# Row sums of six batches moved behind the last second product on TensorE

## The chip, the cores and the metric

The kernel runs on one core of a Trainium2 chip. The metric is the device time of one execution in microseconds, the median of several runs. TensorE does the matmuls, VectorE, ScalarE and GpSimd the elementwise work, SyncE issues most of the transfers. All engines run their own instruction streams in order and wait for each other by semaphores.

## The reference

One decoder layer on `x` of 8 batches x 256 tokens x 512: an attention, a gated long convolution, and a mixture of experts with 12 experts of which each token takes 3. The change touches only the end of the last part:

```python
out = jnp.zeros_like(x)
for e in range(E):
    ...
    h = jax.nn.relu(jnp.einsum('bsh,hi->bsi', x, w1[e]) + b1[e])
    h = jnp.einsum('bsi,ih->bsh', h, w2[e]) + b2[e]
    out = out + mask[..., None].astype(x.dtype) * (w_e * h)
pooled = out.mean(axis=1)
phi = jax.nn.sigmoid(jax.nn.relu(pooled @ Wp1 + bp1) @ Wp2 + bp2)
phi_mask = (phi > 0.7).astype(out.dtype)[:, :, None]
return out * (1.0 - phi_mask * 0.8)
```

So each batch needs the mean of `out` over its 256 tokens, from it a gate of one number per batch, and then every row of `out` is scaled by its batch's gate and added to the residual.

## The kernel before, in words

The token rows are sorted by expert into 59 tiles of 128 rows (`NTILE = 59`). For each tile the function `experts` runs a first product (128 x 512 by 512 x 1280, L1961 to L1966), the activation, ten transposes (`h_t`, L1974) and a second product (L1984 to L1988, in `ps_y`). Every float32 operand is split into a high and a low part: `hh` and `hl` are the two parts of the hidden values, `w_hi` and `w_lo` those of the weights. The second product is 20 matmuls with `hh` (ten with `w_hi`, ten with `w_lo`), then ten with `hl`. ScalarE writes `hh` (L1896); GpSimd writes `hl` (L1809) after it. ScalarE evacuates the result and scales it (`y`, L1902), the expert's bias is added (for the last tile by VectorE, L1757), and GpSimd scatters the tile's rows by an indirect transfer that adds into `acc` in memory (L1834).

The closing stage works on `acc`, 16 tiles of 128 tokens, two to a batch. Its order of work:

- SyncE, in `@block.sync`, loads all of `acc` early, once 57 tiles have been added, in four transfers of two batches each (L1665, semaphores `early_in`). The last two tiles (`LATE = 2`) are missing from these rows. GpSimd's scatter of the tile before the last waits for all four of them, and GpSimd's work on `hl` of the last tile is queued behind it.
- VectorE adds the two tiles of each batch (L1751) and counts `paired` up.
- TensorE sums the 128 rows of each batch's pair: four matmuls with a column of ones (`pool_early(b)`, L1995), into `ps_pool`. In `tile`, for the last tile, the sums of the first `POOL_FIRST` batches stand between the transposes and the second product; the loop behind all tiles has the sums of the others.
- TensorE then sums the rows of the last two tiles by batch, from `y` itself (`pool_late`, L2003), ScalarE copies the early sums (L1925), VectorE adds them up (L1764), and TensorE runs the gate's two small products (`gate_of`, L2011 and L2016), with ScalarE and VectorE between them (L1928 to L1777).
- Apart from that, SyncE waits for the last scatter and loads `acc` again, complete, in eight transfers of one batch (L1670, 512 KB each).
- VectorE needs the gate and these loads for its 16 closing operations (L1782), two to a batch; after each two SyncE issues a store of a batch to `out` (L1674, 512 KB). The end of the last store ends the program.

What decides how many sums stand ahead of the second product is one constant and the two loops that use it:

```python
for b in range(POOL_FIRST):
    pool_early(b)
...
for b in range(POOL_FIRST, B):
    last = pool_early(b)
last.then_inc(gate_pe, 1)
```

Of the kernel before, what the change touches and what calls it, by code (L numbers as in the profile page):

```python
# [71 lines left out]
X2_PARTS = 2  # L72
NCONST = C_TRASH + 1
LATE = 2
POOL_FIRST = 6


def view(ap, off, dims):
# [1460 lines left out]
def experts(nc, cst, w_hi, w_lo, stage, stage_in, split_done, wcat, b2, b2_sb, b2_in, b2_ready, b1_sb, xnd, x2d, x2,  # L1539
# [10 lines left out]
    with ExitStack() as ctx:  # L1550
# [383 lines left out]
        def _(pe):  # L1934
# [57 lines left out]
            def pool_early(b):  # L1992
                pe.wait_ge(paired, b + 3)
                for k in range(KD):
                    last = nc.tensor.matmul(ps_pool[:, k * B + b:k * B + b + 1], early(b)[:, 0, k * P:(k + 1) * P],  # L1995
                                            ones, start=True, stop=True)
                return last
# [21 lines left out]
            def tile(i, j, par, w1_next, x_next):  # L2019
# [3 lines left out]
                else:  # L2023
                    pe.wait_ge(paired, 2)
                    for b in range(POOL_FIRST):
                        pool_early(b)
# [13 lines left out]

            for b in range(POOL_FIRST, B):
                last = pool_early(b)
# [139 lines left out]
```

## Time and profile before

| what | value |
|---|---|
| median of three runs | 1473.56 us (1473.38 to 1476.54) |
| span of the profiled execution | 1471.8 us |
| TensorE, matmuls | 1362.8 us busy, 93% of the span |
| mean granted TensorE clock | 0.955 of full speed |
| DMA over the span | 152.42 MB, mean 104 GB/s |

The span goes from the first to the last instruction of the one execution that was profiled; the time of that execution itself is not given, the timed runs are 1.6 to 4.7 us above its span. Times in the rows are microseconds from the start of the span. The granted clock is a share of 2.4 GHz: 1.00 is that, 0.50 is 1.2 GHz, and a mean between the two in a window means that the clock changed within it. PEld is TensorE's weight load, which stands ahead of each matmul. A row of the timeline has the start, the duration, engine, line, operation, tiles and count, and in brackets the idle time ahead of it with what ended it. A row of windows has the stretch, its length, the busy time of each engine with the number of instructions, the clock, the DMA share and the rate.

### The profile page before, as it was taken

How to read it: one execution, taken by the hardware profiler on the slowest of the kernel's cores; microseconds unless marked ns; L12 is line 12 of the kernel's file. 1: busy time of each engine (PE TensorE's matmuls, PEld its weight loads, DVE VectorE, ACT ScalarE, POOL GpSimd, SP SyncE). 2: the span in 40 equal slices, each digit the busy share in tenths (PEclk: the TensorE clock that was granted, in tenths of full speed). 3: DMA queues.
4: the chain of work that ended last, by engine and by line, in shares of the span. 5: the costliest groups of instructions: out<-in, count | busy, mean ns of one | idle time of the engine just before them, and what ended most of it. 6: DMA issues, size and time to landing. Idle time of an engine off the chain costs nothing.

```text
span 1471.8 us, 27775 instructions
## 1 busy us (share of the span) xinstructions
PE 1362.8 (93%) x7868; PEld 1136.4 (77%) x7869; DVE 827.3 (56%) x1197; ACT 698.6 (47%) x1878; POOL 845.1 (57%) x955
## 2 busy tenths in 40 slices
PE   5999998799998279999999999999999999999993
PEld 4777776577776268888888888888888888888883
DVE  7788887499998884746174444647443453000013
ACT  3657666154555225444454444445444454444530
POOL 0456545254564067767577676777767777565640
PEclk9999998899998579999999999999999999999985
DMA  7000000163334435545254444446444443251246
GB/s 272 1 1 0 0 0 27 49 213 100 105 112 150 152 107 131 139 123 143 60 156 112 107 100 121 120 116 163 103 117 93 128 114 79 37 155 36 33 132 235
DMA packets 77576, 152.42 MB, mean 104 GB/s; under 512 B 9120, under 2 KB 13728, under 8 KB 77024
## 3 DMA queue, kind: packets, MB, share of 16 engines
q1 hardware_dynamic: 62496, 115.09, 25.0%
q0 software_dynamic: 14320, 35.40, 12.3%
q10 hardware_dynamic: 720, 1.44, 0.3%
q8 instruction: 21, 0.34, 0.1%
q14 instruction: 19, 0.16, 0.0%
HBM read 119.31 MB, written 32.59 MB: 103 GB/s over the span
## 4 chain that ended last, share of the span: by engine, by line
PE 62%; DMA 2%; DVE 0%; SPq 0%; issue 0%; ACT 0%; DVEq 0%; POOL 0%; POOLq 0%
PE ps_h L1961 9%; PE ps_h L1962 9%; PE ps_h L1966 9%; PE ps_y L1984 9%; PE ps_y L1985 9%; PE ps_y L1988 9%; PE ps_td L1974 4%; PE ps_xd L1946 2%; DMA w_lo<-acc 1%; DMA xg<-xnd,gidx 0%; PE ps_xd L1995 0%; DMA acc<-y,si 0%; SPq L1670 0%; DVE w_lo L1751 0%; DVE w_lo L1782 0%
## 5 line engine op out<-in xcount | busy, mean ns | idle before, releaser
L1961 PE MATMUL ps_h<-w_hi,xh 128*128 x708 | 249.5, 363 | 1.4 <-ACT xh L1877 1.4
L1962 PE MATMUL ps_h<-w_lo,xh 128*128 x708 | 244.2, 356 | 0.0
L1984 PE MATMUL ps_y<-w_hi,hh 128*128 x590 | 237.1, 402 | 0.0
L1985 PE MATMUL ps_y<-w_lo,hh 128*128 x590 | 231.4, 392 | 0.0
L1686 DVE TENSOR_TENSOR w_lo<-stage,w_hi 128x512 f32 x220 | 214.5, 975 | 28.6 <-DVE w_hi L1684 2.9
L1819 POOL TENSOR_TENSOR y<-y,b_sb 128x512 f32<-128x512 f32 x58 | 81.9, 1411 | 209.0 <-ACT y L1902 209.0
L1809 POOL TENSOR_TENSOR hl<-h,hh 128x1280 fp32r<-128x1280 f32 x59 | 182.8, 3098 | 16.9 <-ACT hh L1896 16.5
L1883 ACT ACTIVATE h<-ps_h 128x512 f32<-128x512 f32 x177 | 80.6, 528 | 199.7 <-POOL hl L1809 190.8
L1902 ACT ACTIVATE y<-ps_y,wt 128x512 f32<-128x512 f32 x59 | 40.6, 689 | 274.8 <-PE ps_y L1988 274.8
L1966 PE MATMUL ps_h<-w_hi,xl 128*128 x708 | 164.9, 355 | 0.0
L1892 ACT ACTIVATE h<-ps_td,b_now 128x128 f32<-128x128 f32 x590 | 159.2, 394 | 3.9 <-PE ps_td L1974 1.2
L1961 PEld LDWEIGHTS ps_h<-w_hi,xh 128*128 128x128 f32 x708 | 134.2, 190 | 21.7 <-issue 2.1
L1962 PEld LDWEIGHTS ps_h<-w_lo,xh 128*128 128x128 f32 x708 | 134.6, 190 | 19.2
L1684 DVE CAST w_hi<-stage 128x512 f32 x220 | 141.8, 645 | 6.0 <-DMA stage<-in_wcat 5.3
L1988 PE MATMUL ps_y<-w_hi,hl 128*128 x590 | 143.5, 389 | 0.0
L1727 DVE TENSOR_TENSOR tick<-cst 128x1 f32<-128x1 f32 x11 | 3.4, 313 | 242.3 <-PE ps_h L1966 242.3
L1966 PEld LDWEIGHTS ps_h<-w_hi,xl 128*128 128x128 f32 x708 | 121.8, 190 | 18.6
L1984 PEld LDWEIGHTS ps_y<-w_hi,hh 128*128 128x128 f32 x590 | 111.9, 190 | 22.1
L1985 PEld LDWEIGHTS ps_y<-w_lo,hh 128*128 128x128 f32 x590 | 112.0, 190 | 21.6
L1988 PEld LDWEIGHTS ps_y<-w_hi,hl 128*128 128x128 f32 x590 | 110.7, 188 | 23.0
L1834 POOL DMA_INDIRECT acc<-y,si x59 | 100.5, 1703 | 28.3 <-issue 14.6
L1805 POOL TENSOR_TENSOR xl<-xf,xh 128x512 fp32r<-128x512 f32 x59 | 77.8, 1319 | 39.3 <-ACT xh L1877 38.6
(256 smaller groups left out, 2570.7 us busy)
## 6 DMA issues: line engine op xcount, KB each, us to landing
stage<-in_wcat SPq DMA_DIRECT2D x220, 256.0 KB
front<-in_ctx_rev SPq DMA_DIRECT2D x32, 192.0 KB, 2.4
w_lo<-in_wcat SPq DMA_DIRECT2D x4, 1280.0 KB, 12.1
acc<-added_c POOLq DMA_DIRECT2D x1, 4352.0 KB, 17.4
front<-kpad SPq DMA_DIRECT2D x16, 256.0 KB, 3.5
toe<-kpad SPq DMA_DIRECT2D x16, 256.0 KB, 3.6
x2d<-xs SPq DMA_DIRECT2D x16, 256.0 KB, 2.4
xnd<-xn_c SPq DMA_DIRECT2D x16, 256.0 KB, 2.0
```

The lines of the kernel that those rows point to most:

```text
L1684: nc.vector.tensor_copy(hi, stage[:, c % NSTAGE]).then_inc(w_rounded, 1)
L1686: nc.vector.tensor_tensor(lo, stage[:, c % NSTAGE], hi.bitcast(F32), ALU.subtract).then_inc(split_done, 1)
L1809: nc.gpsimd.tensor_tensor(hl[:], h[:], hh[:].bitcast(F32), ALU.subtract).then_inc(hl_ready, 1)
L1819: nc.gpsimd.tensor_tensor(y[:, par], y[:, par], view(b2_sb[:], (e % 2) * D, [[1, D]]), ALU.add)\
L1834: pool.indirect_dma_start(acc, bass.IndirectOffsetOnAxis(ap=si[:, par:par + 1], axis=0), y[:, par], None, compute_op=ALU.add).then_inc(add ...
L1892: last = nc.scalar.activation(h[:, k * P:(k + 1) * P], ps_t[:, k // 4, (k % 4) * P:(k % 4 + 1) * P], ACT.Relu, bias=b1_now[:, k:k + 1])
L1961: nc.tensor.matmul(out, x_hi, part(w_hi, e, k * FF + lo, hi - lo), start=(k == 0), stop=False)
L1962: nc.tensor.matmul(out, x_hi, part(w_lo, e, k * FF + lo, hi - lo), start=False, stop=False)
L1966: last = nc.tensor.matmul(out, xl[:, k * P:(k + 1) * P], part(w_hi, e, k * FF + lo, hi - lo), start=False, stop=(k == KD - 1))
L1984: nc.tensor.matmul(ps_y[:], h_hi, part(w_hi, e, KD * FF + k * D, D), start=(k == 0), stop=False)
L1985: nc.tensor.matmul(ps_y[:], h_hi, part(w_lo, e, KD * FF + k * D, D), start=False, stop=False)
L1988: last = nc.tensor.matmul(ps_y[:], hl[:, k * P:(k + 1) * P], part(w_hi, e, KD * FF + k * D, D), start=False, stop=(k == KF - 1))
```

## The change

One constant goes from 6 to 2. With it the row sums of batches 2 to 5 stand behind the last second product, together with those of 6 and 7, and only those of batches 0 and 1 stand ahead of it. No instruction is added or taken away, and no other engine's program changes.

```diff
 NCONST = C_TRASH + 1
 LATE = 2
-POOL_FIRST = 6
+POOL_FIRST = 2
```

## Rows read from the trace of the kernel before

**Rows 1.** The page: span, and shares of the chain that ended last, by engine.

```profile
span 1471.8 us, 27775 instructions
...
PE 62%; DMA 2%; DVE 0%; SPq 0%; issue 0%; ACT 0%; DVEq 0%; POOL 0%; POOLq 0%
```

**Rows 2.** The chain that ended last, in order of time: start, us, what.

```profile
1424.51 5.98 PE ps_xd L1995 x32
...
1431.13 0.43 PE ps_y L1985
...
1436.38 0.23 PE ps_y L1984
...
1437.75 2.28 PE ps_y L1988 x10
...
1442.45 4.72 DMA acc<-y,si
...
1450.70 10.37 DMA w_lo<-acc
```

**Rows 3.** Timeline of TensorE's weight loads around the last second product.

```profile
1422.51 4.48 PEld L1995 LDWEIGHTS ps_xd<-cst,w_lo 128*128 128x128 f32 x32
1426.87 3.53 PEld L1995 LDWEIGHTS ps_xd<-cst,w_hi 128*128 128x128 f32 x16
1430.29 0.33 PEld L1984 LDWEIGHTS ps_y<-w_hi,hh 128*128 128x128 f32 x1
...
1437.37 2.23 PEld L1988 LDWEIGHTS ps_y<-w_hi,hl 128*128 128x128 f32 x10
1439.63 1.98 PEld L1995 LDWEIGHTS ps_xd<-cst,w_hi 128*128 128x128 f32 x16
1441.53 2.46 PEld L2003 LDWEIGHTS ps_h<-xf,y 128*128 128x128 f32 x16
1444.43 0.29 PEld L2011 LDWEIGHTS ps_td<-xf,w_lo 128*128 128x128 f32 x1 [0.45 <-DVE xf L1764]
```

**Rows 4.** Timeline of VectorE, ScalarE, GpSimd and SyncE's queue in the closing stage.

```profile
1420.63 1.29 DVE L1751 TENSOR_TENSOR w_lo<-w_lo 128x512 f32<-128x512 f32 x2 [15.80 <-DMA w_lo<-acc]
...
1425.60 1.27 ACT L1896 ACTIVATE hh<-h 128x1280 fp32r<-128x1280 f32 x1
...
1430.49 3.50 POOL L1809 TENSOR_TENSOR hl<-h,hh 128x1280 fp32r<-128x1280 f32 x1
...
1450.96 5.39 DVE L1782 SCALAR_TENSOR_TENSOR w_lo<-w_lo,xf,w_hi 128x512 f32<-128x512 f32 x8
...
1461.10 1.42 DVE L1782 SCALAR_TENSOR_TENSOR w_lo<-w_lo,xf,w_hi 128x512 f32<-128x512 f32 x2 [0.42 <-DMA w_lo<-acc]
...
1462.54 0.37 SPq L1674 DMA_DIRECT2D out<-w_lo  x1
```

**Rows 5.** Windows of the closing stage.

```profile
1425.50:1426.00 0.50, 0.50 (x5) 0.50 (x4) 0.23 (x1) 0.47 (x2) 0.00 (x0) 0.65 1.04 406
...
1435.50:1436.00 0.50, 0.50 (x3) 0.36 (x3) 0.00 (x0) 0.00 (x0) 0.00 (x0) 0.61 0.00 0
...
1442.50:1443.00 0.50, 0.50 (x5) 0.50 (x5) 0.19 (x1) 0.00 (x0) 0.50 (x1) 0.71 0.00 0
1443.00:1448.50 5.50, 4.66 (x22) 4.47 (x21) 0.19 (x1) 0.43 (x2) 1.01 (x1) 0.50 0.43 51
1449.10:1456.60 7.50, 0.46 (x3) 0.36 (x2) 6.34 (x13) 0.21 (x1) 0.00 (x0) 0.50 1.05 401
1461.00:1470.50 9.50, 0.00 (x0) 0.00 (x0) 1.42 (x2) 0.00 (x0) 0.00 (x0) 0.50 1.05 406
```

**Rows 6.** Issue to landing: a 256 KB store, the 512 KB loads (L1670), the closing stores (L1674).

```profile
x2d<-xs SPq DMA_DIRECT2D x16, 256.0 KB, 2.4
...
DMA to landing us min/median/max: 3.6/6.8/10.4
...
DMA to landing us min/median/max: 8.8/9.7/10.0
```

## The prediction

> **What bounds the kernel now.** I read four views: the page first, then the chain that ended last, then the timeline of the last 50 us engine by engine, and last the same stretch in windows with the granted clock and the DMA rate.
>
> The page says that TensorE holds 62% of the chain that ended last and no other engine more than 2% [rows 1]. So a saving anywhere else is hidden, except at the very end, where TensorE has nothing more to do and one transfer follows another. The change lies there.
>
> The chain in order of time [rows 2] shows the stage. The reader should see three things. First, just before the last second product stands a piece of 5.98 us of L1995: the row sums of the batches (each matmul in float32 leaves two records, so 4 matmuls of a batch leave 8; the 32 records in this piece are batches 2 to 5). The second product, L1984 on, starts when they are through. Second, after the product comes the scatter of the last tile, 1442.45 to 1447.17, and only then the eight loads of the sums. Third, the chain then runs in transfers: the last load is under way until 1461.07.
>
> The windows say what kind of an end that is: the DMA engines move 401 GB/s from 1449.1 to 1456.6 and 406 GB/s from 1461.0 to 1470.5 [rows 5]. 4.19 MB of loads and 4.19 MB of stores go through one after the other, and the last of eight stores, issued at 1462.54, needs at least 8.8 us to land, because others are before it [rows 4, 6]. So the end hangs on the start of the loads; the gate, which lets VectorE start its 16 closing operations at 1450.96 [rows 4], has some slack. How much is the question of this case, since the change moves work from before the product to a place before the gate.
>
> **What the change takes from the front.** The sums of batches 2 to 5 leave the place ahead of the product. Those of 0 and 1 stay: 16 records, for which VectorE's inputs are there at 1421.92 [rows 4], run from 1422.51 at the full clock. At that clock 16 records take 1.90 us (1439.63 to 1441.53 [rows 3]), so they end at 1424.4. What is late next is hh: ScalarE writes it until 1426.87 [rows 4]. With 0.05 us for the handover (an estimate; VectorE's last operation ends at 1462.52 and the store is issued at 1462.54, which would be 0.02) the product's first weight load moves from 1430.29 to 1426.92, by 3.37 us.
>
> The 20 matmuls with hh take 7.08 us before (1430.29 to 1437.37 [rows 3]): at first 0.43 us each, later 0.23 [rows 2]. Taken over, they end at 1434.00. The last ten need hl, which GpSimd has ready at 1430.49 + 3.50 = 1433.99 [rows 4]; it starts hl behind the scatter of the tile before, which waits for the batch loads, so this doesn't move. With the handover the ten start at 1434.04 instead of 1437.37. **That is 3.33 us earlier**, and however fast the product were, it can't be more: hl is the wall behind it. The scatter of the last tile and the loads move with it, 3.33 us.
>
> The 7.08 us hang on the clock. In the half us from 1435.5 the mean granted clock is 0.61, so the rise from 1.2 to 2.4 GHz comes at about 1435.9, 5.6 us after the product started [rows 5]. I take the same 5.6 us. If the rise kept its moment instead, 1435.9, all 20 would run slowly (rival 2).
>
> The Trainium skill, page "TensorE: Matmul & The Clock Gate", section "Why this matters for your kernels", advises against idle gaps on TensorE between bursts of matmuls, since an idle stretch sends the clock back to half. That speaks against this change, which opens a gap from 1424.4 to 1426.92. By the row the fall is paid already: the mean clock is 0.65 from 1425.5 to 1426.0, a fall at about 1425.65, though the engine was busy with sums without a pause [rows 5]; so the gap adds nothing to the sum here, where by the rule alone one would charge the product's slow start to the change, 7.08 less 20 x 0.228, or 2.5 us.
>
> **What the change puts behind the product.** 48 records stand there instead of 16, and pooling of the last two tiles (L2003) and the gate (L2011) are queued behind them on TensorE. Their price depends on the clock again. At 2.4 GHz a record takes 1.90 / 16 = 0.119 us, at 1.2 GHz 3.53 / 16 = 0.2205 us (1426.87 on [rows 3]). Both times that such sums follow dense work the clock falls about 3.1 us later: 1425.65 after 1422.51, and 0.71 from 1442.5, that is 1442.7 after 1439.63 [rows 3, 5]. So, from 1436.30 (1439.63 less 3.33): 3.1 us with 26 records at the full clock, then 22 at 0.2205, 4.85 us, to 1444.25. The 16 records of L2003 at the low clock: 3.53 us, and 0.44 from their last weight load (1441.53 + 2.46 = 1443.99) to the first of L2011 at 1444.43 [rows 3]. L2011 starts at 1448.22, **3.79 us later than before**. From there nothing changes: the clock was at 0.50 there before too [rows 5]. VectorE's closing operations start at 1450.96 + 3.79 = 1454.75.
>
> **The end.** There are now two limits. (a) The transfers: 1471.8 - 3.33 = 1468.5. (b) The gate: 16 operations at 5.39 / 8 = 0.674 us, 10.78 us [rows 4], none waiting, since the loads, alone on the engines, are through about 10.4 us after their first byte (4.19 MB at 401 to 406 GB/s), near 1456.2. The last ends at 1465.53 and its store is issued at 1465.55. No backlog is before it: a store of 512 KB takes 1.29 us at 406 GB/s and one comes each 1.35 us. How long a lone store of 512 KB takes to land is not in the trace. From below: 2.4 us, a store of half the size [rows 6]; from above 3.6, the quickest load of this size [rows 6]. The smaller store with its missing 256 KB at 406 GB/s gives 3.05; I take 3.3, between it and the load. Landing to the end of the span took 0.46 (1462.54 + 8.8 to 1471.8). So 1465.55 + 3.3 + 0.46 = **1469.3**. The later limit is the gate: **2.5 us less than the span of 1471.8**. Ends: 2.2 less with 3.6, and 3.3 less with 2.4, where (a) takes over.
>
> The sum is made against the profiled span; the three timed runs lie 1.6 to 4.7 us above it and their median, 1473.56, is what I subtract from: 1473.56 - 2.5 = 1471.1.
>
> Edits at no price: SyncE's waits, VectorE's adds of pairs and the scatter of the tile before keep their order and count. The sums' ScalarE copy (L1925) moves behind 48 records, but VectorE needs it only behind L2003, which comes later on TensorE; its cover is 1.76 us of L2003's first half.
>
> **Rivals.**
>
> 1. *The gate doesn't come later.* If the clock stayed up under the sums, 48 records would take 5.7 us and L2003 1.9, L2011 would start at 1444.35, as before, and the transfers alone would set the end: 3.3 us less, 1470.2. So would a landing at the low end. Against it stand the two falls under exactly such sums [rows 5]; the trace has no case where they held the clock.
>
> 2. *The clock rises when it did, not 5.6 us after the product starts.* Then 20 matmuls at 0.43 end at 1435.45, the first of the ten with hl at 1435.9, nine more at 0.228, and the sums start at 1437.93, only 1.70 earlier. L2011 comes at 1437.93 + 3.1 + 4.85 + 3.53 + 0.44 = 1449.85, VectorE's closing operations 6.53 later at 1456.38, and the end another 14.56 later (10.78 + 0.02 + 3.3 + 0.46) at 1470.9: 0.9 us less, 1472.7. For it: one rise alone is shown here, and nothing in these rows says that the product set its moment. The Trainium skill, same page, Part 1 ("The HAM clock gate"), says that the gate's observation runs free and doesn't restart with the kernel's work; by that the rise could come sooner or later after the start in any execution, and the profile here can't show it.
>
> 3. *Slower: the clock doesn't rise in the last product at all.* Thirty matmuls at 0.427 end at 1439.7, 48 records at 0.2205 at 1450.3, L2011 starts at 1454.3, the end is 1454.3 + 6.53 + 14.56 = 1475.4: 3.6 us more, 1477.1. It needs the gap of 2.5 us to do what the sums in that place didn't. It decides once L2011 starts after 1471.8 - 14.56 - 6.53 = 1450.7, 6.3 us later than now. Against it: before the change too the product started at 0.50 and dense matmuls raised the clock.
>
> **How the numbers follow.** About 0.2% (2.95 us) is what a measurement of this kernel can tell from no change. Forecast (2.2 to 3.3 us less): 0.60, of which 0.08 lies beyond 2.95. Rival 1: 0.18, beyond it too. Rival 2: 0.14, within. Rival 3: 0.04. Left for a wait that I don't see: 0.04, half of it slower. Faster 0.26, same 0.68, slower 0.06. The forecast's own range is 1470.2 to 1471.4; down to 1469.8 the range takes in rival 1 with the loads a little quicker alone, and up to 1473.3 rival 2 and a change that gives nothing.
>
> **What the profile after would show.** L1984's first weight load about 3.4 us earlier against the end of hh, with some 2.5 us of idle TensorE ahead of it; L1988 right behind the end of hl, TensorE waiting for GpSimd by no more than 0.1 us or so; the eight loads 3.3 us earlier; L1995 with 48 records behind L1988 in about 8 us and a clock that falls in their midst; VectorE's first L1782 almost 4 us later, with no waits for loads between the 16; DMA at a low share for a moment before the first store, and stores that land in 3 to 4 us, not 9. Wrong would be: a product that starts late or stays slow (the front's gain is then smaller), stores that are still queued behind each other at the end (the transfers are the limit, rival 1), or a first L1782 after 1457.3 (the change costs time).

## The result, and the profile after

The changed kernel took 1467.76 us, median of five runs (1466.01 to 1470.35), the kernel before 1473.38 us in its five. The ratio is 0.9963 with a 95% interval of 0.9951 to 0.9974: 5.6 us less, where 2.5 were forecast, and 2.0 us below the low end of the range. The profiled execution tells another size: its span is 1468.6 us against 1471.8, 3.2 us less. In every run on record the time is 1.7 to 1.9 us above the span, so the profiled executions are those of 1473.56 and 1470.35 us, and the second is the slowest of its five. Most of what follows is about these two numbers, 5.6 and 3.2.

First the closing stage. The timeline of TensorE's weight loads in the changed kernel, which answers to [rows 3]:

```profile
1422.62 1.86 PEld L1995 LDWEIGHTS ps_xd<-cst,w_lo 128*128 128x128 f32 x16
1427.24 0.28 PEld L1984 LDWEIGHTS ps_y<-w_hi,hh 128*128 128x128 f32 x1 [2.75 <-issue]
...
1434.21 2.23 PEld L1988 LDWEIGHTS ps_y<-w_hi,hl 128*128 128x128 f32 x10
1436.48 1.98 PEld L1995 LDWEIGHTS ps_xd<-cst,w_lo 128*128 128x128 f32 x16
1438.38 5.94 PEld L1995 LDWEIGHTS ps_xd<-cst,w_hi 128*128 128x128 f32 x32
1444.19 3.53 PEld L2003 LDWEIGHTS ps_h<-xf,y 128*128 128x128 f32 x16
1448.18 3.48 PEld L2011 LDWEIGHTS ps_td<-xf,w_lo 128*128 128x128 f32 x16 [0.45 <-DVE xf L1764]
```

The 48 records of sums stand behind L1988 now, and L2011 starts at 1448.18, where the forecast had 1448.22. The timelines of the other engines, against [rows 4]:

```profile
1425.70 1.27 ACT L1896 ACTIVATE hh<-h 128x1280 fp32r<-128x1280 f32 x1
...
1430.62 3.53 POOL L1809 TENSOR_TENSOR hl<-h,hh 128x1280 fp32r<-128x1280 f32 x1
...
1454.69 10.69 DVE L1782 SCALAR_TENSOR_TENSOR w_lo<-w_lo,xf,w_hi 128x512 f32<-128x512 f32 x16
...
1444.08 3.98 SPq L1670 DMA_DIRECT2D w_lo<-acc  x8
...
1456.13 9.65 SPq L1674 DMA_DIRECT2D out<-w_lo  x8
```

hh ends at 1426.97, 0.10 us later than in the trace before, so up to here both executions ran alike. hl is ready at 1434.15, and the ten matmuls with hl start at 1434.21, with no idle time of TensorE before them: the 20 matmuls with hh end just when hl does, as the forecast had it (1434.00 and 1433.99). VectorE's 16 closing operations run without a gap in 10.69 us. Last, the time the closing stores take to land, and four windows, against [rows 5, 6]:

```profile
DMA to landing us min/median/max: 2.7/2.8/2.8
...
1425.50:1426.00 0.50, 0.00 (x0) 0.00 (x0) 0.14 (x1) 0.47 (x2) 0.00 (x0) 0.82 1.03 401
...
1432.00:1433.00 1.00, 1.00 (x4) 0.76 (x4) 0.00 (x0) 0.00 (x0) 1.00 (x1) 0.67 1.01 96
...
1439.00:1440.00 1.00, 1.00 (x9) 1.00 (x9) 0.00 (x0) 0.00 (x0) 0.71 (x1) 0.74 0.00 0
...
1456.00:1457.00 1.00, 0.00 (x0) 0.00 (x0) 1.00 (x3) 0.00 (x0) 0.00 (x0) 0.50 0.16 57
```

Stores land in 2.8 us instead of 8.8 or more; the clock falls at about 1425.8, as it did at 1425.65 before; it rises at about 1432.7, 5.4 us after the product's start, and falls again at about 1439.5, 3.0 us after the sums begin; the transfers stand nearly still from 1456 to 1457, between the last load and the first store.

So in the traces the stage is 3.3 us shorter. From the end of hh to the end of the span it was 1471.8 - 1426.87 = 44.93 us and is 1468.6 - 1426.97 = 41.63 us. This stretch is the measure for the experiments, because each trace gives it by itself.

### The profile page after: what moved, and what is told of

Same layout as the page of the kernel before. It is cut to its first block, busy times and chain, and to the rows that moved or that the text cites. A ratio compares the mean times of both kernels' runs of the same rounds, so it can differ in the third digit from the quotient of the medians.

```text
span 1468.6 us, 27775 instructions
## 1 busy us (share of the span) xinstructions
PE 1363.1 (93%) x7868; PEld 1136.8 (77%) x7869; DVE 825.4 (56%) x1197; ACT 697.5 (47%) x1878; POOL 843.4 (57%) x955
## 4 chain that ended last, share of the span: by engine, by line
PE 63%; DVE 1%; DMA 0%; issue 0%; ACT 0%; DVEq 0%; POOL 0%
PE ps_h L1961 9%; PE ps_y L1984 9%; PE ps_h L1962 9%; PE ps_h L1966 9%; PE ps_y L1985 9%; PE ps_y L1988 9%; PE ps_td L1974 4%; PE ps_xd L1946 2%; DVE w_lo L1782 1%; PE ps_xd L1995 1%; DMA xg<-xnd,gidx 0%; PE ps_td L2011 0%; PE ps_h L2003 0%; PE ps_td L2016 0%; DVEq L1550 0%
## 5 line engine op out<-in xcount | busy, mean ns | idle before, releaser
L1984 PE MATMUL ps_y<-w_hi,hh 128*128 x590 | 237.1, 402 | 2.7 <-issue 2.7
L1686 DVE TENSOR_TENSOR w_lo<-stage,w_hi 128x512 f32 x220 | 209.7, 953 | 28.6 <-DVE w_hi L1684 2.9
L1988 PE MATMUL ps_y<-w_hi,hl 128*128 x590 | 143.6, 389 | 0.0
L1984 PEld LDWEIGHTS ps_y<-w_hi,hh 128*128 128x128 f32 x590 | 111.9, 190 | 24.8 <-issue 2.8
L1988 PEld LDWEIGHTS ps_y<-w_hi,hl 128*128 128x128 f32 x590 | 110.8, 188 | 23.0
```

Source lines behind the costliest of these rows:

```text
L1686: nc.vector.tensor_tensor(lo, stage[:, c % NSTAGE], hi.bitcast(F32), ALU.subtract).then_inc(split_done, 1)
L1984: nc.tensor.matmul(ps_y[:], h_hi, part(w_hi, e, KD * FF + k * D, D), start=(k == 0), stop=False)
L1988: last = nc.tensor.matmul(ps_y[:], hl[:, k * P:(k + 1) * P], part(w_hi, e, KD * FF + k * D, D), start=False, stop=(k == KF - 1))
```

## The experiments

All traces in one table. b_again is the kernel before once more, a_again and a_third are the changed kernel once more, and the others are told below. Times are us after the end of hh in the same trace; the stretch runs from there to the end of the span.

| kernel | hh ends | span | L1984 starts | L1988 starts | loads issued | first L1782 | stretch |
|---|---|---|---|---|---|---|---|
| before | 1426.87 | 1471.8 | 3.42 | 10.50 | 20.32 | 24.09 | 44.93 |
| b_again | 1428.24 | 1473.1 | 3.45 | 10.49 | 20.35 | 24.12 | 44.86 |
| changed | 1426.97 | 1468.6 | 0.27 | 7.24 | 17.11 | 27.72 | 41.63 |
| a_again | 1426.37 | 1468.0 | 0.26 | 7.24 | 17.03 | 27.75 | 41.63 |
| a_third | 1420.71 | 1462.4 | 0.26 | 7.17 | 16.95 | 27.76 | 41.69 |
| start_late | 1423.75 | 1468.5 | 3.42 | 10.50 | 20.49 | 30.87 | 44.75 |
| drop_mid | 1425.61 | 1467.1 | 0.26 | 7.37 | 16.93 | 20.99 | 41.49 |
| pf4 | 1426.82 | 1468.5 | 0.26 | 7.21 | 17.00 | 24.34 | 41.68 |
| pf0 | 1426.44 | 1471.4 | 0.26 | 7.25 | 17.04 | 31.09 | 44.96 |
| hl_first | 1424.70 | 1467.4 | 0.29 | 7.25 | 17.30 | 27.77 | 42.70 |
| hl_again | 1425.34 | 1467.0 | 0.26 | 7.25 | 17.21 | 27.76 | 41.66 |
| warm | 1425.23 | 1466.7 | 0.26 | 7.26 | 17.03 | 27.58 | 41.47 |
| warm_hl | 1424.52 | 1462.9 | 0.26 | 4.70 | 14.53 | 22.85 | 38.38 |

**a_again, a_third and b_again: where 5.6 us come from.** Both kernels once more, unedited.

> The changed kernel once more, timed in five rounds, with a new trace. Theory A (the closing stage is as in the two traces, 3.2 us shorter, and the rest of the measured 5.6 us is scatter of the executions ahead of that stage): ratio 0.997 to 0.9985 this time; in the new trace the stretch from the end of hh (L1896) to the end of the span is again 41.6 us to within 0.5 us, and hh ends at another moment than 1426.97. Theory B (the moments of the clock within the closing stage differ from execution to execution, and the profiled one was an unlucky one for the changed kernel): ratio 0.995 to 0.997 again; in the new trace hh ends within 0.5 us of 1426.97 and the stretch behind it is 1.5 us or more shorter, with the rise and the falls of the clock elsewhere.

> The kernel before against itself, for the scatter. Both theories: ratio 1.000 within 0.1%. Theory A: its new trace has 44.9 us from the end of hh to the end of the span to within 0.5 us, wherever hh ends. Theory B: that stretch differs by 1 us or more from 44.9, the clock's rise in the last product at another moment than 5.6 us after its start.

> The changed kernel for the third time, to settle its ratio. Theory A (closing stage 3.27 us shorter in every execution, 44.9 to 41.6 from the end of hh to the end of the span; all scatter arises in the attention before 265 us): ratio 0.9978 within its interval, stretch 41.6. If the change also shortens something ahead of the stage, the ratio is 0.9965 or less once more, and hh ends before 1425 in this trace.

Measured: a_again 1468.77 us (12 runs) against 1473.13 (35 runs), ratio 0.9972, interval 0.9962 to 0.9983; a_third 1469.66 (12 runs) against 1472.37 (17 runs), 0.9982, interval 0.9972 to 0.9993; b_again 0.9998, interval 0.9986 to 1.0010. The stretch is 41.63 and 41.69 in the new traces, 44.86 in that of b_again. Theory B falls: in these five traces the stretch of a kernel repeats to 0.1 us. What moves is the moment at which hh ends, from 1420.71 to 1428.24. One kernel further down, hl_first, has a stretch that differed by 1.0 us between its two traces, so 0.1 us isn't assured for a single one.

Rows of two lines in three traces say where that arises. Each has the least, median and greatest duration in ns, then the first and the last start in us: L798, the attention's last product, and L1974, the transposes of all tiles. First b_again:

```profile
L798 PE MATMUL bank<-pT,vv x512: 272/273/423, 50.0 to 264.7; 90*32 90x128 f32 x171
...
L1974 PE MATMUL ps_td<-cst,h x590: 270/272/326, 537.5 to 1423.9; 128*128 128x128 f32 x197
```

Then start_late:

```profile
L798 PE MATMUL bank<-pT,vv x512: 270/273/298, 47.5 to 260.3; 90*32 90x128 f32 x171
...
L1974 PE MATMUL ps_td<-cst,h x590: 270/272/324, 533.0 to 1419.4; 128*128 128x128 f32 x197
```

And a_third:

```profile
L798 PE MATMUL bank<-pT,vv x512: 269/273/298, 47.2 to 259.4; 90*32 90x128 f32 x171
...
L1974 PE MATMUL ps_td<-cst,h x590: 270/272/327, 530.0 to 1416.3; 128*128 128x128 f32 x197
```

The attention ends at 264.7, 260.3 and 259.4. Between the first and the last transposes of the experts lie 886.4, 886.4 and 886.3 us. Of a_third's 7.5 us on b_again, 5.3 are there at the attention's end, so not all of it as expected, and 2.2 more by 540 us; the rest of the program up to there adds nothing. In all thirteen traces the first and the last transposes lie 886.3 or 886.4 us apart. Windows of the attention's start show what goes with it. First b_again, then start_late:

```profile
20.00:40.00 20.00, 13.95 (x82) 10.11 (x81) 14.93 (x31) 8.44 (x32) 0.70 (x1) 0.74 0.48 176
```

```profile
20.00:40.00 20.00, 14.11 (x91) 10.72 (x90) 16.22 (x34) 10.18 (x41) 0.70 (x1) 0.91 0.49 180
```

The mean granted clock there is 0.74 in the one and 0.91 in the other, and by 50 us the later one is 2.5 us behind (L798's first start). Of the thirteen traces b_again alone has 0.74, and its hh ends last; a_third and start_late alone have 0.91, and theirs end first; the other ten have 0.83, with hh between 1424.5 and 1427.0. That the clock is the cause, or the whole of this scatter, isn't shown: a_third and start_late have the same 0.91 and lie 3.0 us apart.

So a stretch that is 3.27 us shorter in every trace is 0.9978 of 1473, and the ratios 0.9963, 0.9972 and 0.9982 scatter about it. The first interval, of five runs each, doesn't hold 0.9978; the two longer series do. Over all runs on record the changed kernel has a mean of 1468.85 us (29 runs) and the kernel before 1472.81 (78 runs): 3.96 us less, with a 95% interval of about 3.1 to 4.8, which holds 3.27. A gain of up to some 1.5 us ahead of the stage isn't excluded by these runs, but nothing that runs there was changed, and none was isolated. That the rest of the 5.6 us is scatter is thus argued from the longer series and not shown run by run.

**start_late: is it the start of the product?** The sums stay behind, and the product waits for VectorE's last pair sum.

```diff
                     for b in range(POOL_FIRST):
                         pool_early(b)
+                    pe.wait_ge(paired, 2 + B)
```

> The changed kernel, in which the last second product also waits for VectorE's last pair sum, though no sum stands ahead of it: the late start of before, with the sums behind the product. If the gain comes from the earlier start of the product (forecast), it goes: product about 2.5 us later than in the changed kernel, hl no longer in its way, first L1782 and span 2.5 us later, ratio about 0.9995 to 1.001. If what helps is to have the sums out of the way as such, whatever the start, or something ahead of the stage, the ratio stays below 0.998.

Ratio 0.9999, interval 0.9989 to 1.0008, stretch 44.75 us, first L1782 3.15 us later than in the changed kernel. The wait cost 3.2 us rather than the 2.5 of the expectation: VectorE's last sum ends 2.33 us after hh, and TensorE starts 1.09 us after that, for which the trace shows no reason. With the late start the whole gain is gone, so the gain is that of the start, and the sums behind the product bring nothing by themselves.

**drop_mid, pf4 and pf0: what the sums cost where they stand now.** drop_mid leaves out the sums of batches 2 to 5, so that the gates of these batches come out of incomplete sums; the other two move the constant.

```diff
-            for b in range(POOL_FIRST, B):
+            for b in range(6, B):
```

```diff
-POOL_FIRST = 2
+POOL_FIRST = 4
```

```diff
-POOL_FIRST = 2
+POOL_FIRST = 0
```

> The changed kernel without the sums of batches 2 to 5 (their gates come out of other numbers): the start is early and only 16 records stand behind the product, as before. Forecast (gate is the later limit by about 1 us): first L1782 some 6 us earlier than in the changed kernel, end set by the transfers, 0.7 to 1.2 us less than the changed kernel. Rival 1 (the transfers were the limit anyway): no difference to the changed kernel. If the sums behind the product cost all of their 7.5 us at the end: 5 us less.

> Four batches ahead of the last second product instead of two, 32 records behind it instead of 48. The sums of 2 and 3 find their pairs ready 2.3 and 1.8 us before hh ends and fit before it. If the transfers are the limit of the changed kernel and the gate just meets it: product starts as early as in the changed kernel, first L1782 3.5 us sooner after hh (27.7 to 24.2), and the stretch from hh to the end is 41.5, 0.1 less. If the gate is the later limit by about 1 us (forecast): 40.6 or less.

> No sums ahead of the product, 64 records behind it. hl stays the wall, so the product ends as in the changed kernel; 16 more records at 0.2205 us put L2011 and the first L1782 3.5 us later. If the gate is the limit or just meets it: stretch from hh to the end 45.0 us, as long as in the kernel before. If the transfers were the limit with slack: less than 44.

drop_mid: first L1782 6.7 us sooner, stretch 41.49, only 0.14 us less than the changed kernel, where 0.7 to 1.2 were expected; ratio to the kernel before 0.9971, interval 0.9960 to 0.9982. pf4: first L1782 3.4 us sooner, stretch 41.68, no less. pf0: first L1782 3.4 us later, stretch 44.96, 3.3 us more. The last two are one trace each. Taken together they show both limits of the stage. With fewer sums behind, the gate comes sooner and nothing is gained, since the transfers set the end. With more, the end follows the gate one for one. The changed kernel stands where the two meet, and not, as forecast, with the gate behind by 0.8 us. The landing times of the closing stores show it too; here pf4, where VectorE is 3.4 us sooner and the stores queue behind the loads:

```profile
DMA to landing us min/median/max: 6.0/6.2/6.3
```

and pf0's gate, later than in the changed kernel by the 16 records:

```profile
1457.53 10.69 DVE L1782 SCALAR_TENSOR_TENSOR w_lo<-w_lo,xf,w_hi 128x512 f32<-128x512 f32 x16
```

**hl_first, hl_again, warm and warm_hl: the wall behind the product.** hl_first and hl_again (the same kernel) put GpSimd's hl of the last tile ahead of the scatter of the tile before:

```diff
                         .then_inc(y_ready, 1)
+                if isinstance(i, int) and i == NTILE - LATE:
+                    pool.wait_ge(y_ready, i + 2)
+                    h_lo(NTILE - 1)
                 pool.wait_ge(si_ready, i + 1)
...
             def tile(i, par, gather_next=True, x_next=True, later=True):
-                h_lo(i)
+                if not (isinstance(i, int) and i == NTILE - 1):
+                    h_lo(i)
```

warm fills the gap ahead of the product with twelve matmuls that nothing reads; warm_hl has both edits:

```diff
+            def keep_up(e, n):
+                for k in range(n):
+                    nc.tensor.matmul(ps_h[:, 0, 0:D], xh[:, 0:P], part(w_hi, e, KD * FF, D), start=True, stop=True)
...
+                    e = expert_of(i)
                     for b in range(POOL_FIRST):
+                        keep_up(e, 4)
                         pool_early(b)
+                    keep_up(e, 4)
```

> The changed kernel with GpSimd's hl of the last tile ahead of the scatter of the tile before, which waits for the batch loads. hl is then ready some 3.1 us after hh instead of 7.2. If hl is the wall (forecast): only where the 20 matmuls with hh end sooner than hl; with the clock rising 5.3 to 5.6 us after their start they take 7.0 us, and the stretch gets no more than 0.2 us shorter. If hl delays the product in earnest: 1 us or more.

> The order with hl first, once more: the first trace had the product and the gate where the changed kernel has them (+7.25, +27.77 us after hh), but lone stores that took 3.8 to 3.9 us to land instead of 2.7 to 2.8, and a stretch of 42.7 us. If that belongs to one execution: landing 2.8, stretch 41.6 to 41.8. If it belongs to the order: 3.8 and 42.7 again.

> The changed kernel with twelve additional matmuls of 512 columns, into a bank that nothing reads, between the transposes, the two sums and the last product, so that the gap is dense work. If dense work keeps the clock at 2.4 GHz: no fall near 1.2 us before the end of hh, the 20 matmuls with hh take 4.6 us instead of 7.0. If hl is the wall behind them (forecast): the ten with hl still start 7.2 us after hh, the loads 17.1 us after it, and the stretch from hh to the end stays 41.5 to 41.9. If hl isn't the wall: the stretch is 2 us or more shorter. If the clock falls all the same: 7.0 us for the 20, stretch 41.6.

> The same twelve matmuls, and hl of the last tile ahead of the scatter of the tile before. Both walls, the slow clock and hl, are moved: 20 matmuls in 4.6 us from 0.3 to 0.4 us after hh, hl ready by 3.1 us after it, the ten with hl start at +5.0 instead of +7.2, loads and gate 2.2 us sooner, stretch 39.4 us (40.4 if the late landing of the first trace with hl moved belongs to that order), ratio to the kernel before about 0.996. If only one of the two were needed, this and one of the single edits would give the same.

hl_first: the product isn't sooner (7.25 us after hh), as expected, but the stretch came out 1.0 us longer, with stores that landed in 3.8 to 3.9 us. The repeat has 2.8 and 41.66: that microsecond belonged to one execution, and what caused it stays open.

warm: the clock stays at 1.00 until 12.5 us after hh, the 20 matmuls end 2.6 us sooner, and TensorE then waits for hl by just as much. The ten with hl in warm, from the timeline of weight loads:

```profile
1432.49 2.14 PEld L1988 LDWEIGHTS ps_y<-w_hi,hl 128*128 128x128 f32 x10 [2.61 <-POOL hl L1809]
```

Stretch 41.47: faster matmuls alone gain 0.2 us at most. Nor does hl alone gain: in hl_first and hl_again hl is ready 3.05 us after hh, and the ten matmuls with hl start 7.25 us after it all the same, since the 20 matmuls ahead of them take that long at the low clock. In warm_hl both are moved:

```profile
1424.66 2.95 POOL L1809 TENSOR_TENSOR hl<-h,hh 128x1280 fp32r<-128x1280 f32 x1 [3.09 <-ACT hh L1900]
...
1429.22 2.23 PEld L1992 LDWEIGHTS ps_y<-w_hi,hl 128*128 128x128 f32 x10
1431.49 1.98 PEld L1999 LDWEIGHTS ps_xd<-cst,w_lo 128*128 128x128 f32 x16
1433.39 3.65 PEld L1999 LDWEIGHTS ps_xd<-cst,w_hi 128*128 128x128 f32 x32
```

and a window of it, for the clock:

```profile
1437.00:1438.00 1.00, 1.00 (x7) 1.00 (x7) 0.00 (x0) 0.20 (x1) 0.00 (x0) 0.53 0.74 135
```

The ten with hl (L1992 in this kernel) start 4.70 us after hh, and the stretch is 38.38 us, 3.25 less than in the changed kernel. That is 1.0 us better than expected: the sums ran longer at the full clock, 3.65 us for the last 32 records instead of 5.94, so that the gate came 4.9 us sooner; the loads were issued 2.6 us sooner, and the end came 23.85 us after that instead of 24.5. Its stores take 4.4 to 4.8 us to land, so they queue, and the transfers are the limit; from 10 to 13 us after the loads are issued they run at 408 GB/s, where the kernel before has 283. Ratio to the kernel before 0.9952, interval 0.9938 to 0.9965: 1466.04 us against 1473.22, the best version here. The stretch is from one trace.

## Why the prediction was right and wrong

Right, by its own steps:

- *The front.* hh ends, the product starts, hl is ready when its turn comes: L1988 starts 3.26 us sooner after hh (10.50 to 7.24), forecast 3.33. hl is a wall, as warm shows with 2.61 us of waiting, but not the only one: hl_first and hl_again, with hl early, start L1988 at 7.25, so the low clock holds it at the same place. The handover from hh to the product took 0.26 to 0.29 us in place of the estimated 0.05, in every kernel in which the product waited for hh; what it consists of stays open.
- *The clock.* It rose 5.4 us after the product's start (5.6 assumed) and fell 3.0 us into the sums (3.1 assumed). Rival 2 didn't come: the rise moved with the product. Nor did rival 3: the product started at the low clock, and the clock rose under it. But neither delay is a rule. The rise was seen for two starts of the product only, about 0.3 and 3.4 us after hh. And in warm_hl, where the sums begin 7.0 us after hh, the clock falls 5.6 us into them, at 1437.06; that is 12.5 us after hh, as in the changed kernel.
- *The sums behind.* L2011 3.65 us later after hh (17.56 to 21.21 us), forecast 3.79; the first L1782 at 27.72 us, from 24.09.

On the rule of the Trainium skill, page "TensorE: Matmul & The Clock Gate", section "Why this matters for your kernels", that idle gaps between bursts of matmuls send the clock back to half: the trace agrees that the clock is low behind the gap, but it also fell in the same place without one [rows 5]. The page names a least length for such a gap, which the prediction left out, and the 2.75 us here don't reach it; so the 2.5 us that the prediction would charge "by the rule alone" are no charge of the page's. pf0, in which TensorE has nothing to do there, has the fall at the same place once more, 3.1 to 3.2 us after its last transposes, as in the kernel before and in the changed one:

```profile
1425.00:1425.50 0.50, 0.00 (x0) 0.00 (x0) 0.14 (x1) 0.47 (x2) 0.00 (x0) 0.76 1.05 410
```

So what TensorE did after the transposes, sums without a pause, two batches of sums and a gap, or nothing, made no difference to the fall; the matmuls of warm did.

On Part 1 ("The HAM clock gate") of that page, by which the gate's observation runs free and doesn't restart with the kernel, so that the rise varies from run to run: no such variation shows here, and none of these traces speaks against the page. In the eight kernels with the early start and the low clock the rise comes 5.3 to 5.4 us after the product's start, though hh itself ends up to 6.3 us apart; but in all of them the last fall also lies at the same place, 1.1 to 1.3 us before hh ends, so the product always met the gate at the same moment after a fall. What it would do at another moment isn't shown.

Wrong in size: the step "I take 3.3, between it and the load", for a lone store of 512 KB. It lands in 2.8 us. The page of the kernel before has a second store of 256 KB, beside the one of 2.4 us that the prediction went by:

```profile
xnd<-xn_c SPq DMA_DIRECT2D x16, 256.0 KB, 2.0
```

By the prediction's own working, with 256 KB more at 406 GB/s, that one gives 2.65 us, and the two together 2.65 to 3.05. With 2.8, and the closing operations at their 10.69 us, the gate's limit is 1454.69 + 10.69 + 0.02 + 2.8 + 0.46 = 1468.7, and the transfers' is 1444.08 + 24.6 = 1468.7: the two meet, the stage gains the full 3.3 us of the front, and rival 1 is half right, by the landing and not by its clock. That is 0.8 us of the miss.

Wrong altogether: the step from the sum to the range, "their median, 1473.56, is what I subtract from" with a low end of 1469.8. It took the sum of one stage for the difference of two medians and gave the range no term for executions that differ ahead of that stage. With 3.3 in place of 2.5 the same step gives 1470.3, still 2.5 us above what five runs gave. What the runs showed in its place: hh ends anywhere between 1420.7 and 1428.2 in thirteen traces, almost nothing of that arises after 540 us, and medians of five runs carry it. The base of the subtraction was a smaller part: the kernel before has a median of 1473.1 us over 78 runs, 0.4 below the 1473.56. The median of the changed kernel over its 29 runs is 1468.9, 1.1 us above that of the first five, and still 0.9 below the low end; how much of that rest is scatter stays open. The spread of the three runs that were shown, 1473.38 to 1476.54, already gave notice; other runs of the kernel before lie between 1466.9 and 1475.5.

## What to carry to other kernels

Where a stage ends in two chains, a gain ahead of their fork is worth what the later of both lets through, and work moved from ahead of the fork onto one branch is free as long as the other stays the later one; pf4, drop_mid and pf0 found that point in three kernels. Of three walls (late sums, low clock, hl) the last two stood at the same place behind the first: they gave 3.25 us together and 0.2 us or less alone, and only an experiment that moves both shows it. Where single executions scatter by more than the change is worth, compare the stretch from one fixed event of the trace to the end: it repeated to 0.1 us where the spans differed by 6. One trace in thirteen, hl_first, was off by 1.0 us even so, so a single trace needs a second.

## What the runs showed of the hardware that wasn't expected

- Sums of one column per matmul keep TensorE busy without a pause, yet the clock falls to 0.50 under them, at the same place as with TensorE idle (pf0); with twelve matmuls of 512 columns among 16 such records it stayed at 2.4 GHz (warm, warm_hl).
- A store of 512 KB with nothing before it lands in 2.7 to 2.9 us, in seven of eight traces with such stores; in hl_first 3.8 to 3.9.
- The start of the attention scatters by several us between executions of an unchanged program, with a mean clock of 0.74, 0.83 or 0.91 from 20 to 40 us.
